# Key rotation with three buffers, another order on GpSimd, and V1's copies spread over four weight chunks

## The chip, the cores and the metric

The kernel runs on the 8 cores of one Trainium2 chip. Each core runs the same program on its own share of the queries; the cores exchange nothing. The metric is device time in microseconds of the slowest core, as the median of several runs. The engines are named as in the profile: PE (matrix engine; PEld is its weight load), DVE (vector engine), ACT (scalar engine), POOL (GpSimd), SP (which issues all DMAs here).

## The reference

A transformer layer on 2048 tokens of width 512. First attention: the four weights are quantised to three levels per group of 128, q, k and v are the products of x with them, q and k are turned by rotary embedding, 16 heads of width 32, causal softmax, output product, residual and layer norm. Then a gated feed-forward with int8 weights (inner width 2048), residual and layer norm.

```python
q, k, v = (split_heads(_bitlinear(x, w)) for w in (w_q, w_k, w_v))
q, k = _apply_rope(q, cos, sin), _apply_rope(k, cos, sin)   # x1*cos - x2*sin, x1*sin + x2*cos
probs = softmax(where(causal, -inf, q @ k.T * scale))
x = _layernorm(x + _bitlinear(merge(probs @ v), w_o))
x = _layernorm(x + ffn(x))
```

## The kernel before

Each core takes every eighth token as its own 256 queries and computes keys and values for all 2048 tokens. Three programs follow each other: `project_program` (quantise the weights, project, rotate, find the maxima of the scores; to about 178 us), `attention_program` (to about 263 us) and `feed_forward_program`. The order on every engine is written out by hand; engines wait on semaphores only. The change touches `project_program` alone.

**Precision.** Products run on fp32r parts: each operand is split into a high part (a copy to fp32r) and a low part (the value less its high part), and a product is three matmuls (high by high, high by low, low by high) for each of four chunks of the inner width.

**Weights.** Twelve weight chunks (four each for v, k, q; `NW`) pass through ACT (magnitude and sign), PE (`mean_magnitudes`), DVE (`scale_and_mask`), POOL (`quantise`), ACT (`high_weights`) and DVE (`low_weights`). ACT's loop over the chunks also does the token high parts (`high_tokens`) and copies V's products out of PSUM (`copy_values`): V0 at chunk 4 and V1, two tiles each, at chunks 8 and 9. PE runs V1's four products in the same stretch, with a `mean_magnitudes` after each.

**Products.** `PRODUCTS` gives the order for PE: v0, v1, k0, q, k1, v2, k2, k3, v3, four tiles each (a tile is 128 rows of a product by 512 tokens, 256 for q). Products from the fifth on share a ring of three PSUM banks; `multiply` waits until the bank's former product has been copied (`values_copied`) or read by the cosine (`cos_done`). The fourth bank holds the shuffled tile.

**Rotation.** For the tile with number u (`TURN`; k0, q, k1, k2, k3: 20 tiles):
- DVE, `swap_and_cosine(u)`: swap the halves of each head into the fourth bank (L650), product with the cosine into `rotated` (L658). Then, for q tiles, `low_tokens(3, g)` (L640, tokens of block 2, which needs ACT's `high_tokens(3)`), or half of the maxima due. Then `by_sine(u)`: product with the sine into `turned` (L666).
- POOL, `add_parts(u)`: add the two in `rotated` (L326).
- ACT, `high(u)`: the high part into `k_hi` or `q_hi` (L530, L536).
- POOL, `low(u)`: the low part into `k_lo` or `q_lo` (L340).
- SP stores both parts of k in DRAM (`store_keys`); attention loads them again into `k_slots`.

`rotated` and `turned` have two buffers each, by u % 2. The cosine of u waits for the high and the low part of u-2, the sine of u for the addition of u-2. On POOL the addition of u stands in front of the low part of u-1. On ACT the high part of u-1 is dealt with at the product behind it, and there behind what that product asks of ACT: `clear_diagonal` (L543, at q3 and k1's first), `place_queries` (L553, at k1's second and third) come before it, `high_tokens(3)` (L516, at the first two q products) after it.

**Maxima.** Beside v2, k2, k3 (and 16 beside v3's second tile) PE computes scores of a block of keys with the core's queries, `max_unit` (L443, with a mask, L448), into two pairs of banks in turn; DVE takes the running maximum, `take_max` (L674 for the first key tile, L678). A unit waits until the maximum of the unit two before has been taken. The first unit also waits for `place_queries`.

Of the kernel before, what the change touches and what calls it, by code (L numbers as in the profile page):

```python
# [5 lines left out]
ALU = mybir.AluOpType  # L6
ACT = mybir.ActivationFunctionType
# [8 lines left out]
P = 128  # L16
# [30 lines left out]
def at_least(eng, sem, value):  # L47

    if value > 0:
        eng.wait_ge(sem, value)  # L50
# [62 lines left out]
def project_program(nc, x_t, xq_t, w_t, rope, rope_q, hidden, parts, v_all, q_hi, q_lo, tail_rows, mask, ident16,  # L113
# [8 lines left out]
    with ExitStack() as ctx:  # L122
        def sb(name, shape, dt):
            return ctx.enter_context(nc.sbuf_tensor("pj_" + name, shape, dt))
# [5 lines left out]
        rope_t = sb("rope_t", [P, 2, 2, BLK], F32)  # L130
        rope_own = sb("rope_own", [P, 2, TQ], F32)
        turned = sb("turned", [P, 2, BLK], F32)
        rotated = sb("rotated", [P, 2, BLK], F32)
        k_hi = sb("k_hi", [P, 2 * G, BLK], F32R)
        k_lo = sb("k_lo", [P, G, BLK], F32R)
        run_max = sb("run_max", [P, G, HG, TQ], F32)
# [40 lines left out]
        def bank_of(r):  # L177

            return r if r < TB else (r - TB) % RING
# [36 lines left out]
        with nc.Block() as block:  # L216
# [87 lines left out]
            @block.gpsimd  # L304
            def _(pool):
                def quantise(n):

                    pool.wait_ge(signed, n + 1)
                    pool.wait_ge(mask_done, n + 1)
                    nc.gpsimd.tensor_tensor(w_abs[:, n % 4, :], w_abs[:, n % 4, :], w_sign[:, n % 4, :],  # L310
                                            ALU.mult).then_inc(quant_done, 1)

                def low_tokens(i, ks):
                    kind, b = X_LOADS[i]
                    for k in ks:
                        pool.wait_ge(x_hi_done, KC * i + k + 1)
                        to, hi = ((xt_lo[:, b % 2, k, :], xt_hi[:, b % 2, k, :]) if kind == "b" else
                                  (xq_lo[:, k, :], xq_hi[:, k, :]))
                        nc.gpsimd.tensor_tensor(to, raw_tokens(i)[:, k, :], hi.bitcast(F32),
                                                ALU.subtract).then_inc(x_lo_by_pool, 1)  # L320

                def add_parts(u):
                    w, _ = tokens(u)
                    pool.wait_ge(cos_done, u + 1)
                    pool.wait_ge(sin_done, u + 1)
                    nc.gpsimd.tensor_tensor(rotated[:, u % 2, 0:w], rotated[:, u % 2, 0:w], turned[:, u % 2, 0:w],  # L326
                                            ALU.add).then_inc(rope_done, 1)

                def low(u):
                    w, _ = tokens(u)  # L330
                    kind, b, g = ROTATED[u]
                    pool.wait_ge(split_hi, u + 1)
                    if kind == "q":
                        to, hi = q_lo[:, g, :], q_hi[:, g, :]
                    else:
                        if b:

                            pool.wait_ge(lo_stored[g], 16 * b)
                        to, hi = k_lo[:, g, :], k_hi[:, (b % 2) * G + g, :]
                    nc.gpsimd.tensor_tensor(to, rotated[:, u % 2, 0:w], hi.bitcast(F32), ALU.subtract).then_inc(split_lo, 1)  # L340

                nc.gpsimd.memset(mean_of[:], 0.5 / QGRP).then_inc(consts, 1)
                nc.gpsimd.memset(ones[:], 1.0).then_inc(ones_set, 1)
                nc.gpsimd.memset(ident[:], 0.0).then_inc(ident_zeroed, 1)
                pool.wait_ge(ident_zeroed, 1)
                nc.gpsimd.affine_select(out=ident[:], in_=ident[:], compare_op=ALU.not_equal, fill=1.0, base=0,
                                        pattern=[[-1, P]], channel_multiplier=1).then_inc(consts, 1)

                nc.gpsimd.memset(tail_rows[:], 0.0).then_inc(tail_step, 1)
                pool.wait_ge(tail_step, 1)  # L350
                nc.gpsimd.affine_select(out=tail_rows[:], in_=tail_rows[:], compare_op=ALU.not_equal, fill=1.0, base=-MROW,
                                        pattern=[[-1, HG]], channel_multiplier=1).then_inc(tail_step, 1)
                nc.gpsimd.memset(neg_max[:].bitcast(F32), 0.0).then_inc(rows_zeroed, 1)
                pool.wait_ge(consts, 2)
                nc.gpsimd.tensor_copy(ident16[:], ident[:]).then_inc(consts, 1)
                for n in range(NW):
                    quantise(n)
                    if n in (2, 3, 4, 5):
                        low_tokens(1, [n - 2])
                    if n in (8, 9):  # L360
                        low_tokens(2, range(2 * (n - 8), 2 * (n - 8) + 2))
                pending = None
                for product in PRODUCTS:
                    u = TURN.get(product)
                    if u is not None:
                        add_parts(u)
                    if pending is not None:
                        low(pending)
                    pending = u
                    if product in (("k", 2, 0), ("k", 2, 1)):  # L370
                        low_tokens(4, range(2 * product[2], 2 * product[2] + 2))

                pool.wait_ge(max_ready, NM)
                pool.wait_ge(split_lo, len(ROTATED))
                for n, (r, h) in enumerate(STACK_BY_POOL):
                    at_least(pool, stacked_by_pool, n)
                    nc.gpsimd.tensor_copy(*stacked(r, h)).then_inc(stacked_by_pool, 1)
# [117 lines left out]
            def _(act):  # L495
# [22 lines left out]
                def copy_values(b, t):  # L518
                    r = NUMBER["v", b, t]
                    act.wait_ge(prod_ready, r + 1)  # L520
                    if b == 2 and t == 0:

                        act.wait_ge(w_lo_done, NW)
                    nc.scalar.activation(v_all[:, b * TB + t, :], ps[:, bank_of(r), :], ACT.Copy).then_inc(values_copied, 1)  # L524

                def high(u):
                    kind, b, g = ROTATED[u]
                    act.wait_ge(rope_done, u + 1)
                    if kind == "q":
                        nc.scalar.activation(q_hi[:, g, :], rotated[:, u % 2, 0:TQ], ACT.Copy).then_inc(split_hi, 1)  # L530
                        return
                    if b >= 2:

                        act.wait_ge(hi_stored[g], 16 * (b - 1))
                        act.wait_ge(max_ready, UNIT[(b - 1) * TB - 1, g] + 1)
                    nc.scalar.activation(k_hi[:, (b % 2) * G + g, :], rotated[:, u % 2, :], ACT.Copy).then_inc(split_hi, 1)  # L536

                def clear_diagonal(gs):

# [18 lines left out]
                for n in range(NW):  # L558
                    if n:
                        if n + KC - 1 < NW:  # L560
                            magnitude_and_sign(n + KC - 1)
                    high_weights(n)
                    if n == 0:
                        high_tokens(0, [2, 3])
                    if n in (1, 2):
                        high_tokens(1, range(2 * n - 2, 2 * n))
                    if n == 4:
                        for t in range(TB):
                            copy_values(0, t)
                    if n in (6, 7):  # L570
                        high_tokens(2, range(2 * (n - 6), 2 * (n - 6) + 2))
                    if n in (8, 9):
                        for t in range(2 * (n - 8), 2 * (n - 8) + 2):
                            copy_values(1, t)
                def place_maxima(g):

                    act.wait_ge(max_back, g + 1)
# [44 lines left out]
            def _(dve):  # L622
# [20 lines left out]
                def swap_and_cosine(u):  # L643
                    r = NUMBER[ROTATED[u]]
                    w, table = tokens(u)
                    kind, b, _ = ROTATED[u]
                    dve.wait_ge(prod_ready, r + 1)

                    at_least(dve, sin_done, u)
                    nc.vector.stream_shuffle(ps[:, TURN_BANK, 0:w], ps[:, bank_of(r), 0:w], swap).then_inc(swapped, 1)  # L650
                    if kind == "q":
                        dve.wait_ge(rope_own_loaded, 16)
                    else:
                        dve.wait_ge(rope_loaded[b % 2], 16 * (b // 2 + 1))

                    at_least(dve, split_hi, u - 1)
                    at_least(dve, split_lo, u - 1)
                    nc.vector.tensor_tensor(rotated[:, u % 2, 0:w], ps[:, bank_of(r), 0:w], table[:, 0, :],  # L658
                                            ALU.mult).then_inc(cos_done, 1)

                def by_sine(u):
# [680 lines left out]
```

## Time and profile before

| | |
|---|---|
| time, median of 3 runs | 339.95 us (339.24 to 341.2) |
| the profiled execution's own time | 342.2 us |
| its span (slowest core; all cores 332.1 to 340.2) | 340.2 us |
| PE busy | 282.7 us (83%) |
| DVE busy | 219.1 us (64%) |
| ACT busy | 141.7 us (42%) |
| POOL busy | 119.1 us (35%) |
| mean granted clock, both dies | 0.939 and 0.941 |

The profile shows one execution on its slowest core. Busy shares are means over stages with different limits, so a stage is read from its own stretch. The granted clock is a share of TensorE's full 2.4 GHz; 0.5 is its lower level.

### The profile page before, as it was taken

What the parts mean: (1) busy time and instruction counts of PE and PEld (TensorE: products, weight loads), DVE (VectorE), ACT (ScalarE), POOL (GpSimd) and SP (SyncE); (2) the same over time, 40 slices, a digit from 0 to 9 for tenths busy, and PEclk for the clock granted to TensorE, in tenths of its full rate; (3) what the DMA queues carried; (4) which work ended last, traced back from release to release, by engine and by line L of the source; (5) the groups of instructions that cost most, each with busy time, mean ns of one, the idle gap of its engine ahead of it and who ended that gap; (6) DMA issues with size and microseconds to landing.
All of it is one profiled execution on the core that took longest, in us unless ns stands there. A gap on an engine that the chain in (4) does not pass through costs nothing. (4 is left out here: it accounts for less than half of the span.)

```text
span 340.2 us, 5332 instructions; the slowest of 8 cores (332.1 to 340.2 us)
## 1 busy us (share of the span) xinstructions
PE 282.7 (83%) x1988; PEld 213.0 (63%) x1988; DVE 219.1 (64%) x336; ACT 141.7 (42%) x231; POOL 119.1 (35%) x112
## 2 busy tenths in 40 slices
PE   0899979749669999898988899985999758999980
PEld 0376658646347776566766566763677448999970
DVE  0696667446478899777566799895599533551115
ACT  2874751147411110143774346664266044533320
POOL 2287374654650038455500430220401011442223
PEclk9999979999969999999997879999699795999997
DMA  6936521344323002239796629999900000000001
GB/s 86 308 131 132 179 69 56 154 129 122 121 80 138 0 17 79 108 112 237 257 214 158 157 68 235 229 217 212 254 31 2 0 0 0 2 1 2 0 2 62
DMA packets 17273, 37.07 MB, mean 109 GB/s; under 512 B 2144, under 2 KB 2656, under 8 KB 17120
## 3 DMA queue, kind: packets, MB, share of 16 engines
q1 hardware_dynamic: 17248, 36.73, 40.7%
q8 instruction: 16, 0.26, 0.3%
q14 instruction: 9, 0.07, 0.1%
HBM read 27.81 MB, written 8.91 MB: 108 GB/s over the span
## 5 line engine op out<-in xcount | busy, mean ns | idle before, releaser
L951 ACT ACTIVATE at_probs<-ps 128x1024 f32<-128x1024 f32 (+7 forms) x64 | 38.3, 624 | 31.8 <-PE ps L859 31.2
L975 DVE TENSOR_TENSOR at_acc<-at_probs,at_acc 128x960 f32<-128x960 f32 (+14 forms) x60 | 48.6, 809 | 4.6 <-ACT at_probs L951 0.9
L326 POOL TENSOR_TENSOR pj_rotated<-pj_rotated,pj_turned 128x512 f32<-128x512 f32 (+1 forms) x20 | 23.5, 1174 | 58.7 <-DVE pj_turned L666 58.7
L678 DVE TENSOR_TENSOR pj_run_max<-ps,pj_run_max 128x960 f32<-128x960 f32 (+14 forms) x60 | 39.9, 686 | 6.3 <-PE ps L448 5.6
L443 PE MATMUL ps<-q_diag,pj_k_hi 128*128 128x256 f32 (+8 forms) x100 | 29.1, 358 | 10.3 <-DVE pj_run_max L674 5.1
L401 PE MATMUL ps<-wv_hi,xt_hi 128*128 128x512 f32 x64 | 30.7, 479 | 3.5 <-ACT v_all L524 2.0
L536 ACT ACTIVATE pj_k_hi<-pj_rotated 128x512 fp32r<-128x512 f32 x16 | 10.1, 631 | 50.6 <-POOL pj_rotated L326 50.6
L401 PE MATMUL ps<-xt_hi,wk_hi 128*128 128x512 f32 x64 | 28.5, 446 | 2.8 <-issue 2.6
L443 PEld LDWEIGHTS ps<-q_diag,pj_k_hi 128*128 128x128 f32 x100 | 18.9, 193 | 17.7 <-DVE pj_run_max L678 8.1
L1246 DVE SCALAR_TENSOR_TENSOR v_all<-ps,s_gu,v_all 128x256 f32<-128x256 f32 x16 | 7.7, 483 | 31.7 <-PE ps L1149 30.1
L1125 POOL TENSOR_TENSOR ff_fuse_lo<-v_all,ff_fuse_hi 128x256 fp32r<-128x256 f32 x16 | 15.0, 937 | 36.8 <-ACT ff_fuse_hi L1201 36.8
L819 POOL TENSOR_TENSOR at_w_abs<-at_w_abs,at_w_scale 128x512 f32<-128x512 f32 x4 | 5.7, 1416 | 61.8 <-DVE at_w_abs L983 61.8
L401 PE MATMUL ps<-wv_lo,xt_hi 128*128 128x512 f32 x64 | 26.0, 407 | 0.0
L401 PE MATMUL ps<-wv_hi,xt_lo 128*128 128x512 f32 x64 | 25.8, 403 | 0.0
L401 PE MATMUL ps<-xt_lo,wk_hi 128*128 128x512 f32 x64 | 25.1, 392 | 0.0
L401 PE MATMUL ps<-xt_hi,wk_lo 128*128 128x512 f32 x64 | 25.1, 392 | 0.0
L310 POOL TENSOR_TENSOR v_all<-v_all,pj_run_max 128x512 f32<-128x512 f32 x12 | 17.0, 1417 | 22.8 <-DVE v_all L629 22.7
L386 PE MATMUL ps<-v_all,mean_of 128*128 128x512 f32 x24 | 15.0, 737 | 9.6 <-ACT v_all L500 9.6
L875 PE MATMUL ps<-at_probs,v_all 128*32 128x256 f32 (+15 forms) x512 | 22.9, 299 | 0.0
L658 DVE TENSOR_TENSOR pj_rotated<-ps,pj_rope_t 128x512 f32<-128x512 f32 x16 | 11.0, 689 | 16.4 <-POOL pj_k_lo L340 14.1
L340 POOL TENSOR_TENSOR pj_k_lo<-pj_rotated,pj_k_hi 128x512 fp32r<-128x512 f32 x16 | 20.5, 1287 | 0.0
L524 ACT ACTIVATE v_all<-ps 128x512 f32<-128x512 f32 x16 | 9.2, 594 | 27.0 <-PE ps L401 26.9
(165 smaller groups left out, 685.6 us busy)
## 6 DMA issues: line engine op xcount, KB each, us to landing
parts<-pj_k_hi SPq DMA_DIRECT2D x16, 256.0 KB, 2.4
parts<-pj_k_lo SPq DMA_DIRECT2D x16, 256.0 KB, 2.2
xt_hi<-parts SPq DMA_DIRECT2D x15, 256.0 KB, 9.7
xt_lo<-parts SPq DMA_DIRECT2D x15, 256.0 KB, 9.7
v_all<-w_t SPq DMA_DIRECT2D x12, 256.0 KB, 7.9
x_raw<-x_t SPq DMA_DIRECT2D x6, 512.0 KB, 5.9
w_i<-w_ffn SPq DMA_DIRECT2D x4, 768.0 KB, 12.5
wk_hi<-parts SPq DMA_DIRECT2D x9, 256.0 KB, 9.8
```

Source lines behind the costliest of these rows:

```text
L310: nc.gpsimd.tensor_tensor(w_abs[:, n % 4, :], w_abs[:, n % 4, :], w_sign[:, n % 4, :], ALU.mult).then_inc(quant_done, 1)
L326: nc.gpsimd.tensor_tensor(rotated[:, u % 2, 0:w], rotated[:, u % 2, 0:w], turned[:, u % 2, 0:w], ALU.add).then_inc(rope_done, 1)
L340: nc.gpsimd.tensor_tensor(to, rotated[:, u % 2, 0:w], hi.bitcast(F32), ALU.subtract).then_inc(split_lo, 1)
L386: nc.tensor.matmul(ps[:, 4 + n % 4, :], mean_of[:], w_abs[:, n % 4, :], start=True, stop=True).then_inc(mean_ready, 1)
L401: last = nc.tensor.matmul(to, lhs, rhs, start=(k == 0 and n == 0), stop=(k == KC - 1 and n == 2))
L443: nc.tensor.matmul(to, keys, q_diag[:, g, n * heads:(n + 1) * heads, TQ - made:], start=True, stop=False)
L658: nc.vector.tensor_tensor(rotated[:, u % 2, 0:w], ps[:, bank_of(r), 0:w], table[:, 0, :], ALU.mult).then_inc(cos_done, 1)
L678: nc.vector.tensor_tensor(there, here, there, ALU.max).then_inc(max_taken, 1)
L875: last = nc.tensor.matmul(ps_y[rows, g % 2, 0, seen(e)], v_all[:, j, g * P + h * HD:g * P + (h + 1) * HD], probs[:, e % PR, h, seen(e)], s ...
L951: nc.scalar.activation(to, here[:, :, :, seen(e)], ACT.Exp, scale=SCALE).then_inc(exp_done, 1)
L975: nc.vector.tensor_tensor(a, p, a, ALU.add).then_inc(added, 1)
L1125: nc.gpsimd.tensor_tensor(fuse_lo[:, o % 2, :], fuse[:, o % 2, :], fuse_hi[:, o % 2, :].bitcast(F32), ALU.subtract).then_inc(fuse_lo_done, 1)
```

## The change

1. `rotated` gets a third buffer; its index is u % 3 everywhere, and the cosine of u waits for the high and low part of u-3 (written `split_hi`, `split_lo` of u-2). `turned` keeps two.
2. On POOL, the low part of the tile before now stands in front of the addition, not behind it.
3. ACT copies one tile of V1 at each of the weight chunks 6, 7, 8 and 9, not two at 8 and two at 9.

```diff
-        rotated = sb("rotated", [P, 2, BLK], F32)
+        rotated = sb("rotated", [P, 3, BLK], F32)
...
                 for product in PRODUCTS:
                     u = TURN.get(product)
+                    if pending is not None:
+                        low(pending)
                     if u is not None:
                         add_parts(u)
-                    if pending is not None:
-                        low(pending)
                     pending = u
                     if product in (("k", 2, 0), ("k", 2, 1)):
                         low_tokens(4, range(2 * product[2], 2 * product[2] + 2))
...
-                    if n in (8, 9):
-                        for t in range(2 * (n - 8), 2 * (n - 8) + 2):
-                            copy_values(1, t)
+                    if 6 <= n <= 9:
+                        copy_values(1, n - 6)
...
-                    at_least(dve, split_hi, u - 1)
-                    at_least(dve, split_lo, u - 1)
-                    nc.vector.tensor_tensor(rotated[:, u % 2, 0:w], ps[:, bank_of(r), 0:w], table[:, 0, :],
+                    at_least(dve, split_hi, u - 2)
+                    at_least(dve, split_lo, u - 2)
+                    nc.vector.tensor_tensor(rotated[:, u % 3, 0:w], ps[:, bank_of(r), 0:w], table[:, 0, :],
                                             ALU.mult).then_inc(cos_done, 1)
```

In `add_parts`, `low` and `high` the diff changes only the index of `rotated` in the same way.

## Rows read from the trace of the kernel before

**Rows 1.** Busy time by stretch: engines, granted clock, DMA share, GB/s.
```profile
45.00:49.40 4.40, 4.40 (x12) 3.49 (x13) 3.29 (x5) 1.45 (x3) 3.71 (x4) 0.61 0.14 15
57.00:97.00 40.00, 26.93 (x135) 20.70 (x133) 22.13 (x48) 16.19 (x23) 21.97 (x21) 0.95 0.37 125
97.00:100.80 3.80, 3.80 (x15) 2.52 (x14) 2.90 (x4) 1.12 (x2) 2.55 (x3) 0.58 0.00 0
131.00:158.20 27.20, 23.12 (x120) 16.32 (x119) 20.87 (x42) 7.21 (x8) 16.00 (x13) 1.00 0.45 133
158.20:178.00 19.80, 18.16 (x110) 14.29 (x108) 12.73 (x25) 13.70 (x14) 6.88 (x6) 1.00 0.86 232
```

**Rows 2.** Waits from 57 to 96 us: total us, times, longest.
```profile
DVE pj_rotated L658 <- POOL pj_k_lo L340: 12.1, 6, 2.2
```

**Rows 3.** Timeline of DVE: start, duration, operation, idle time before it.
```profile
56.05 0.68 DVE L666 TENSOR_TENSOR pj_turned<-ps,pj_rope_t 128x512 f32<-128x512 f32 x1
...
61.58 0.69 DVE L658 TENSOR_TENSOR pj_rotated<-ps,pj_rope_t 128x512 f32<-128x512 f32 x1 [1.99 <-POOL pj_k_lo L340]
...
94.55 0.69 DVE L658 TENSOR_TENSOR pj_rotated<-ps,pj_rope_t 128x512 f32<-128x512 f32 x1 [1.93 <-POOL pj_k_lo L340]
95.16 2.34 DVE L674 COPY pj_run_max<-ps 128x1024 f32<-128x1024 f32 x2
```

**Rows 4.** Timeline of POOL, k0 and q.
```profile
56.87 1.29 POOL L326 TENSOR_TENSOR pj_rotated<-pj_rotated,pj_turned 128x512 f32<-128x512 f32 x1 [3.34 <-DVE pj_turned L666]
58.90 1.29 POOL L326 TENSOR_TENSOR pj_rotated<-pj_rotated,pj_turned 128x512 f32<-128x512 f32 x1 [0.74 <-DVE pj_turned L666]
60.15 1.29 POOL L340 TENSOR_TENSOR pj_k_lo<-pj_rotated,pj_k_hi 128x512 fp32r<-128x512 f32 x1
...
75.84 0.74 POOL L340 TENSOR_TENSOR q_lo<-pj_rotated,q_hi 128x256 fp32r<-128x256 f32 x1
```

**Rows 5.** Timeline of PE, the first, third and fifth maximum unit.
```profile
88.44 0.73 PE L443 MATMUL ps<-q_diag,pj_k_hi 128*128 128x512 f32 x2 [0.32 <-ACT q_diag L553]
...
96.43 1.17 PE L443 MATMUL ps<-q_diag,pj_k_hi 128*128 128x480 f32 x2 [5.09 <-DVE pj_run_max L674]
...
100.78 0.57 PE L443 MATMUL ps<-q_diag,pj_k_hi 128*128 128x448 f32 x2
```

**Rows 6.** Waits from 120 to 160 us.
```profile
DVE pj_rotated L658 <- POOL pj_k_lo L340: 6.2, 6, 1.3
PE ps L443 <- DVE pj_run_max L678: 4.4, 6, 0.9
```

**Rows 7.** Timeline of all engines at V1's last product.
```profile
45.00 0.50 PE L401 MATMUL ps<-wv_hi,xt_hi 128*128 128x512 f32 x1 [2.02 <-ACT v_all L524]
...
47.62 0.67 DVE L635 TENSOR_TENSOR q_diag<-v_all,q_diag 128x512 fp32r<-128x512 f32 x1
...
47.84 1.60 POOL L310 TENSOR_TENSOR v_all<-v_all,pj_run_max 128x512 f32<-128x512 f32 x1 [0.69 <-DVE v_all L629]
...
53.56 0.63 ACT L505 ACTIVATE q_diag<-v_all 128x512 fp32r<-128x512 f32 x1 [2.81 <-POOL v_all L310]
```

**Rows 8.** Waits of the whole span, ACT's for the weights' low parts.
```profile
ACT v_all L500 <- DVE wk_lo L635: 2.6, 3, 0.9
```

**Rows 9.** Timeline of ACT: high parts, clears and placings.
```profile
58.19 0.63 ACT L536 ACTIVATE pj_k_hi<-pj_rotated 128x512 fp32r<-128x512 f32 x1 [4.00 <-POOL pj_rotated L326]
...
75.92 0.42 ACT L530 ACTIVATE q_hi<-pj_rotated 128x256 fp32r<-128x256 f32 x1 [2.14 <-POOL pj_rotated L326]
76.24 1.99 ACT L543 ACTIVATE q_diag<-pj_neg_max 128x1024 fp32r<-128x1024 f32 x2
...
82.57 2.15 ACT L553 ACTIVATE q_diag<-q_hi 32x1024 fp32r<-32x1024 f32 x2
```

**Rows 10.** Timeline of all engines, a stretch of the weight chunks.
```profile
24.70 1.61 POOL L310 TENSOR_TENSOR v_all<-v_all,pj_run_max 128x512 f32<-128x512 f32 x1 [0.19 <-DVE v_all L629]
...
25.16 1.70 DVE L635 TENSOR_TENSOR wv_lo<-v_all,wv_hi 128x512 fp32r<-128x512 f32 x1
```

More of the change, by code:

```diff
@@ L325, in add_parts @@
                     pool.wait_ge(sin_done, u + 1)
-                    nc.gpsimd.tensor_tensor(rotated[:, u % 2, 0:w], rotated[:, u % 2, 0:w], turned[:, u % 2, 0:w],
+                    nc.gpsimd.tensor_tensor(rotated[:, u % 3, 0:w], rotated[:, u % 3, 0:w], turned[:, u % 2, 0:w],
                                             ALU.add).then_inc(rope_done, 1)
@@ L339, in low @@
                         to, hi = k_lo[:, g, :], k_hi[:, (b % 2) * G + g, :]
-                    nc.gpsimd.tensor_tensor(to, rotated[:, u % 2, 0:w], hi.bitcast(F32), ALU.subtract).then_inc(split_lo, 1)
+                    nc.gpsimd.tensor_tensor(to, rotated[:, u % 3, 0:w], hi.bitcast(F32), ALU.subtract).then_inc(split_lo, 1)
                 nc.gpsimd.memset(mean_of[:], 0.5 / QGRP).then_inc(consts, 1)
@@ L529, in high @@
                     if kind == "q":
-                        nc.scalar.activation(q_hi[:, g, :], rotated[:, u % 2, 0:TQ], ACT.Copy).then_inc(split_hi, 1)
+                        nc.scalar.activation(q_hi[:, g, :], rotated[:, u % 3, 0:TQ], ACT.Copy).then_inc(split_hi, 1)
                         return
@@ L535, in high @@
                         act.wait_ge(max_ready, UNIT[(b - 1) * TB - 1, g] + 1)
-                    nc.scalar.activation(k_hi[:, (b % 2) * G + g, :], rotated[:, u % 2, :], ACT.Copy).then_inc(split_hi, 1)
+                    nc.scalar.activation(k_hi[:, (b % 2) * G + g, :], rotated[:, u % 3, :], ACT.Copy).then_inc(split_hi, 1)
                 def clear_diagonal(gs):
```

## The prediction

> **What bounds the kernel now.** I read the cores first: eight spans, no die apart from the other; the page shows the slowest core. Then the busy time by stretch [rows 1]. Between 57 and 97 us no engine is full: PE is busy 26.93 us of 40, DVE and POOL about 22 each. Such a stretch is set by a loop of waits. The waits of that stretch [rows 2] name it: DVE's cosine product waits 12.1 us for POOL's low part of k tiles, and it waits for the q tiles' low parts besides.
>
> The timelines show the loop turning [rows 3, 4]. The cosine of tile u needs the buffer of tile u-2, so it waits for low(u-2); POOL runs low(u-2) only behind add(u-1); add(u-1) waits for the sine of u-1, which comes behind the cosine of u-1. One turn for a 512-wide tile: cosine to sine 0.60 (94.55 to 95.16 is the same step on DVE), sine 0.68, hand-over to POOL 0.14 (56.05+0.68 to 56.87), add until the next POOL operation can start 1.25 (58.90 to 60.15), low 1.29, hand-over to DVE 0.14 (60.15+1.29 to 61.58). Sum 4.10 us. DVE's own work for such a tile is 0.60 shuffle, 0.60 cosine, 0.68 sine and about 0.12 between: 2.0 us.
>
> PE is ahead of it all: its banks come free by cosines. The loop ends where DVE, after the cosine of the last k1 tile at 94.55, takes the first maximum at 95.16 [rows 3]; the third maximum unit on PE had waited 5.09 us for that [rows 5], and PE then runs at a granted clock of 0.58 until 100.8 [rows 1], near the lower of its two levels, 1.2 GHz. From 131 to 158 PE is busy 23.12 of 27.2 us [rows 1]; what it lacks is waiting for DVE's maxima (4.4 us), and DVE itself waits 6.2 us for low parts [rows 6].
>
> **V1's copies.** Today PE cannot start V1's last product until ACT, at weight chunk 8, copies the first: a gap of 2.02 us, then a clock of 0.61 over that product [rows 7, 1]. Moved to chunk 6, the copy stands two of ACT's chunks earlier, so the product starts as PE gets free, at 42.98 (45.00 less 2.02), and is through by 46.3 at full clock (4.4 us less the share that the clock of 0.61 took, and the matmul of the means: 3.3). A copy costs ACT about 0.58 wherever it stands; at the head of the chunks behind 6 and 7 ACT waits up to 0.9 us for DVE [rows 8], so the two are hidden there; uncovered they would cost 1.2. What is late next: the last q weight chunk. POOL's product of chunk 10 runs 47.84 to 49.44 and doesn't move. DVE finishes the subtraction at 47.62 and can do its two operations of chunk 11 at once, to 49.5; POOL's product is then through at 51.0 to 51.3, and ACT's high part starts there instead of at 53.56 [rows 7], where it ended a wait of 2.81. That brings DVE's first shuffle forward by 2.3 to 2.5 us. Bounds: 0, if that chunk is held elsewhere, and 2.5. I take 2.3.
>
> **The rotation.** With three buffers the cosine of u needs low(u-3); the sine still needs add(u-2), as `turned` keeps two. With low(u-1) in front of add(u) there is a new wait: POOL stands until ACT has made the high part of u-1, and add(u) is queued behind it. POOL's turn: add 1.28, hand-over to ACT 0.03 (56.87+1.29 to 58.19 [rows 4, 9]), ACT 0.63, hand-over back, low 1.25. ACT to POOL isn't shown in this place; by the nearest hand-overs it is 0.03 to 0.14; I take 0.06, nearer to ACT's other one. Sum 3.25 us (3.22 to 3.33), 0.85 under 4.10, and DVE is no longer inside it.
>
> Worked forward on the old time axis (the 2.3 comes off at the end), adds of k0: 56.87, 60.13, 63.38, 66.63. The second is 1.2 later than now (58.90). DVE reaches the first cosine of q near 63.6 (low of k0's second tile ends at 63.42, and 0.14) and then its low token part, which needs ACT's high tokens; those stand behind the high part of k0's last tile (67.94 to 68.57), so DVE waits there some 5 us and `x_lo` starts near 69.1. This wait takes the place of the one removed, and only in q. In that place POOL runs low until 69.90. A DVE operation with both inputs in SBUF and a POOL operation don't overlap in this trace: at 24.70 POOL's product took 1.61 beside such a DVE operation, and DVE's at 25.16 took 1.70 [rows 10], against 1.29 and 0.68 for operations of that size that run alone [rows 3, 4]. So `x_lo` ends at 70.55, and add of q0 starts at 71.05.
>
> The Trainium skill, page "SBUF — State Buffer", section "SBUF: two separate sides", says it as a rule: DVE and GpSimd share a port pair as an exclusive lock, and a DVE operation with two SBUF inputs blocks against a GpSimd operation that reads SBUF. It speaks against a change that lets both run at once; the trace agrees [rows 10]. By it only the four `x_lo` operations here are hit, and the total comes out as below; without it, 0.7 us better.
>
> From there POOL's adds (0.70 until the next can start, 256 wide [rows 4]) follow at 72.97, 74.89 and 77.12 with ACT's high parts (0.42) and its two clears (1.99 for two [rows 9]) in the loop. ACT sets it now: high of q3 at 78.15, first pair of place_queries 78.66, high of k1's first tile at 80.75, second pair 81.4 to 83.5 (2.15 each [rows 9]). The first maximum unit starts behind that pair: 83.55 instead of 88.44 [rows 5]. PE may come later: it has no free bank from about 67 to 71.8 and may fall to the lower clock, then reaching the unit at 84.3. DVE's cosine of k1's last tile needs low of k1's first (81.44+1.28+0.14=82.9) and its own product, 83.0 to 84.4; so the first maximum is taken at 84.45 to 85.2. I take 84.8: 10.4 us before 95.16.
>
> **Restart.** From PE's third maximum unit to its fifth it takes 4.35 us now (96.43 to 100.78 [rows 5]), at the clock of 0.58. Without the 5 us gap, DVE's maxima of 1.17 each and the sine between set it: about 2.9. Gain 1.4; bounds 0 and 1.6.
>
> **k2 and k3.** The cosine's wait for low (6.2 us) goes: low(u-3) is done a tile ago. POOL has 3.25 us of work per tile where a tile lasts 5 (27.2 us hold a little over five), and keeps up also with the two pairs of `xt_lo` in k2. PE then loses its 4.08 idle us (27.2 less 23.12); DVE is busy 20.87 us there, less than PE's 23.12 [rows 1], so PE sets it. I take 4.1; bounds 0 (DVE and PE wait for each other in small pieces) and 4.4.
>
> Edits without cost: the third buffer itself, and the DMAs. SP's order is the same; the stores of k come earlier with their tiles. Stores of low parts go out one step sooner relative to the add.
>
> **Sum.** 2.3 + 10.4 + 1.4 + 4.1 = 18.2 us. The profiled execution took 342.2 us (span 340.2, 2.0 around it): 324.0. It lies 2.25 over the median of 339.95, so the median comes to 321.7.
>
> **Rivals.**
> - ACT in the loop is dearer than I think: the clears and placings fall wholly between high parts, and `x_lo` later. Four such operations of about 1 us more: 321.7 + 4.1 = 325.8. For it: POOL now stands behind ACT. Against: ACT is busy 16.19 of 40 us there.
> - DVE and PE lock in k2 and k3, and the 4.1 us isn't got: 325.8. For: two maximum banks only. Against: DVE has 2.2 us less work there than PE (20.87 and 23.12 [rows 1]).
> - The keys' loads end later than the shortened work: the DMA share is 0.86 from 158.2 to 178 [rows 1]. If loads come forward by only 14 of 18 us, PE waits 4: 325.7. Against: stores, and so loads, come forward with the low parts.
> - Slower: the hand-over from ACT to POOL. At 0.9 instead of 0.06 POOL's turn is the old 4.10 and DVE is held as now; from there each 0.1 costs 2.0 us over 20 tiles. At 1.1 the loop loses 4, the copies give 2.3 back: 342. Against: every hand-over in these rows is 0.03 to 0.14.
> - The change doesn't do what it says: the sine, kept by two `turned` buffers and one shuffle bank, holds DVE as the cosine did: about 339.5. Against: add(u-2) ends a whole low and add before it is wanted.
>
> **Chances and range.** Forecast 0.62 (its own range 319 to 324.5); dear ACT 0.14; DVE and PE 0.10; key loads 0.08; slower 0.03; no effect 0.03. The three middle ones reach to 326, two of them together to 330. Low end: the loop 11, copies 2.5, restart 1.6, k2 and k3 4.4: 19.5, so 320.4, and 3 us for the spread of the cores (332.1 to 340.2 us). I set 317.5 to 327.5. Below 0.5%, 1.7 us, a measurement of this kernel can't tell a difference from none. Faster 0.93, same 0.03, slower 0.04.
>
> **What would show it.** Right: in the waits, cosine <- low all but gone, and POOL's low <- ACT's high in its place; adds in k1 3.25 us apart; DVE's first maximum between 82 and 83; full clock at that point; V1's last product without a gap; PE nearly full in k2 and k3. Wrong: DVE still stops at the cosine or sine, or the stretch ends earlier and attention begins with a wait for `k_slots`.

## The result and the profile after

The changed kernel takes 324.96 us (median of 4 runs, 323.25 to 326.62) against 339.63 in the same session: a ratio of 0.956, 95% interval 0.950 to 0.962. That is 14.7 us; 18.2 were forecast. The profiled execution took 325.4 us, its slowest core spans 323.5 us. Some executions fall into a slower state, so times, means over executions and ratios from here on leave out runs more than 1.5% above the fastest of their kernel, unless the text names all runs. In the code of the changed kernel every line behind V1's copies (from L575 of the kernel before on) has a number one lower: the cosine is L657, the sine L665, the token low part L639.

First the stretches on the slowest core; columns as in [rows 1].

```profile
41.80:45.40 3.60, 3.60 (x16) 2.63 (x15) 2.68 (x5) 2.77 (x7) 3.55 (x4) 1.00 0.01 2
...
60.00:66.00 6.00, 2.67 (x22) 2.46 (x21) 0.64 (x2) 1.76 (x4) 4.52 (x5) 0.91 0.43 165
66.00:70.00 4.00, 1.28 (x3) 1.12 (x4) 3.71 (x9) 1.91 (x5) 2.45 (x4) 0.50 0.55 154
70.00:75.00 5.00, 5.00 (x19) 3.99 (x19) 4.76 (x13) 4.50 (x7) 3.42 (x5) 0.83 0.30 92
...
115.00:141.00 26.00, 25.70 (x141) 19.08 (x139) 24.16 (x49) 8.22 (x9) 19.63 (x16) 1.00 0.57 159
```

V1's last product (the 41.8 row; it starts at 41.83, without a gap) runs at full clock now. In k2 and k3 (the 115 row, a stretch of them as the 131 row of [rows 1] was) PE is busy 25.70 of 26 us where it was 23.12 of 27.2. But there is a new hole: from 60 to 70 PE has hardly anything to do, and its clock falls to 0.50, the lower level.

POOL's timeline shows the new turn, with the wait for ACT in front of each low part:

```profile
53.73 1.29 POOL L326 TENSOR_TENSOR pj_rotated<-pj_rotated,pj_turned 128x512 f32<-128x512 f32 x1 [3.34 <-DVE pj_turned L665]
55.76 1.30 POOL L340 TENSOR_TENSOR pj_k_lo<-pj_rotated,pj_k_hi 128x512 fp32r<-128x512 f32 x1 [0.74 <-ACT pj_k_hi L536]
57.02 1.29 POOL L326 TENSOR_TENSOR pj_rotated<-pj_rotated,pj_turned 128x512 f32<-128x512 f32 x1
59.05 1.29 POOL L340 TENSOR_TENSOR pj_k_lo<-pj_rotated,pj_k_hi 128x512 fp32r<-128x512 f32 x1 [0.74 <-ACT pj_k_hi L536]
60.31 1.30 POOL L326 TENSOR_TENSOR pj_rotated<-pj_rotated,pj_turned 128x512 f32<-128x512 f32 x1
```

Additions follow each other by 3.29 us. DVE's timeline has its waits in other places:

```profile
60.48 0.42 DVE L657 TENSOR_TENSOR pj_rotated<-ps,pj_rope_own 128x256 f32<-128x256 f32 x1 [0.27 <-POOL pj_k_lo L340]
66.05 1.34 DVE L639 TENSOR_TENSOR xt_lo<-x_raw,xt_hi 128x512 fp32r<-128x512 f32 x1 [5.15 <-ACT xt_hi L516]
...
78.62 0.01 DVE L649 LOAD_MASK_SELECT ps<-ps  x1 [0.84 <-PE ps L401]
...
82.54 2.49 DVE L673 COPY pj_run_max<-ps 128x1024 f32<-128x1024 f32 x2
```

The cosine waits 0.27 us once where it waited some 2 us each time [rows 3], 12.1 us in all [rows 2]. The 5.15 us wait for the token high parts is the new one; at 78.62 DVE waits for PE. The first maximum comes at 82.54, 30.8 us behind the first shuffle (51.70). PE's timeline says why DVE had to wait for it:

```profile
68.72 0.77 PE L401 MATMUL ps<-xt_hi,wk_hi 128*128 128x512 f32 x1 [6.05 <-issue]
...
72.95 0.40 PE L401 MATMUL ps<-xt_hi,wk_hi 128*128 128x512 f32 x1
...
75.69 0.39 PE L401 MATMUL ps<-xt_hi,wk_hi 128*128 128x512 f32 x1
...
81.81 0.61 PE L443 MATMUL ps<-q_diag,pj_k_hi 128*128 128x512 f32 x2
...
84.38 0.59 PE L443 MATMUL ps<-q_diag,pj_k_hi 128*128 128x480 f32 x2
...
86.93 0.57 PE L443 MATMUL ps<-q_diag,pj_k_hi 128*128 128x448 f32 x2
```

It stands 6.05 us without a free bank (the profile names no releaser; the bank it takes is the one that the cosine of q's second tile, at 68.20, has read) and then computes the larger part of k1's first product at the lower clock: 4.23 us, from 68.72 to 72.95, where the second takes 2.74, to 75.69. From the third maximum unit to the fifth it now takes 2.55 us, not 4.35 [rows 5].

Which core is slowest differs from execution to execution, so I also read marks on all eight cores of each profiled execution. Means of eight cores in us; "attention" runs from the first exponential added up to the first layer norm, with its longest core in brackets:

| kernel | first shuffle at | to first maximum | to first negated maximum | to attention | attention (longest) | whole span (slowest) |
|---|---|---|---|---|---|---|
| before | 52.8 | 40.3 | 73.8 | 13.4 | 90.2 (94.0) | 334.9 (340.2) |
| changed | 50.8 | 31.2 | 67.3 | 13.8 | 91.3 (95.4) | 318.6 (323.5) |
| e1, V1's copies | 49.6 | 40.3 | 74.1 | 13.7 | 89.8 (94.0) | 331.8 (334.5) |
| e2, rotation | 52.3 | 31.7 | 67.3 | 13.8 | 91.3 (95.1) | 320.6 (323.7) |
| e3, order | 53.4 | 32.0 | 67.1 | 13.7 | 89.7 (91.1) | 320.3 (321.6) |
| e4, buffer | 53.2 | 27.0 | 67.3 | 13.4 | 91.1 (96.3) | 316.6 (321.5) |
| e6, loads late | 49.8 | 31.5 | 67.3 | 13.7 | 89.9 (92.1) | 316.7 (319.1) |
| e7, tokens first | 50.4 | 29.1 | 68.2 | 13.5 | 91.9 (96.9) | 317.3 (320.7) |
| e8, combined | 50.2 | 25.9 | 67.4 | 13.7 | 88.9 (92.5) | 310.2 (313.9) |
| e9, longer hand-over | 50.8 | 36.0 | 67.8 | 13.7 | 89.9 (94.2) | 322.4 (327.9) |

From before to after the mean core gains 2.0, 9.1 and 6.5 us in the first three columns and loses 0.4 and 1.1 in the next two: 16.3 in all. Each row is one execution. The first shuffle alone moves by several us from core to core; attention is 89.7 to 91.9 us on the mean core of the kernels here whose loads are issued as before, so a difference of 1.1 is within what such kernels differ by.

One thing that makes attention longer is seen on the slowest core's PE and on SP, which issues the loads:

```profile
211.85 1.23 PE L853 MATMUL ps<-q_diag,xt_hi 100*128 100x256 f32 x4 [1.86 <-DMA xt_hi<-parts]
...
219.86 1.22 PE L853 MATMUL ps<-q_diag,xt_lo 100*128 100x256 f32 x4 [2.43 <-DMA xt_lo<-parts]
```

```profile
197.63 3.33 SPq L810 DMA_DIRECT2D s_dn<-s_down  x1
201.01 5.10 SPq L109 DMA_DIRECT2D xt_hi<-parts  x3
206.15 4.53 SPq L109 DMA_DIRECT2D xt_lo<-parts  x3
```

PE waits for keys of the last head group. SP needs 5.10 and 4.53 us to issue loads that take 1.25 elsewhere: the transfers in front of them, among them the feed-forward's weights, still fill the queue. The kernel before had this too, on its slowest core (a wait of 3.11 us at 237); in the profiled executions PE waited for keys in attention on two of its eight cores, 5.3 us added up, and on five of the changed kernel's, 13.5 us.

### The profile page after: what moved, and what is told of

It is laid out like the page before. It is cut to its first block and busy times, and to the rows that moved or that the text cites. A ratio compares the mean times of both kernels' runs of the same rounds, so it can differ in the third digit from the quotient of the medians.

```text
span 323.5 us, 5331 instructions; the slowest of 8 cores (312.8 to 323.5 us)
## 1 busy us (share of the span) xinstructions
PE 278.8 (86%) x1988; PEld 212.9 (66%) x1988; DVE 218.1 (67%) x336; ACT 142.0 (44%) x231; POOL 119.1 (37%) x112
## 5 line engine op out<-in xcount | busy, mean ns | idle before, releaser
L401 PE MATMUL ps<-wv_hi,xt_hi 128*128 128x512 f32 x64 | 30.0, 469 | 1.2 <-DVE wv_lo L634 1.2
L1245 DVE SCALAR_TENSOR_TENSOR v_all<-ps,s_gu,v_all 128x256 f32<-128x256 f32 x16 | 7.7, 484 | 31.7 <-PE ps L1148 30.1
L443 PE MATMUL ps<-q_diag,pj_k_hi 128*128 128x256 f32 (+8 forms) x100 | 27.6, 343 | 0.9 <-DVE pj_run_max L677 0.5
L401 PE MATMUL ps<-wv_hi,xt_lo 128*128 128x512 f32 x64 | 25.1, 392 | 0.0
L401 PE MATMUL ps<-wv_lo,xt_hi 128*128 128x512 f32 x64 | 25.0, 391 | 0.0
L340 POOL TENSOR_TENSOR pj_k_lo<-pj_rotated,pj_k_hi 128x512 fp32r<-128x512 f32 x16 | 20.7, 1291 | 10.6 <-ACT pj_k_hi L536 10.6
L874 PE MATMUL ps<-at_probs,v_all 128*32 128x256 f32 (+15 forms) x512 | 23.9, 308 | 0.1
L386 PE MATMUL ps<-v_all,mean_of 128*128 128x512 f32 x24 | 14.7, 714 | 9.0 <-ACT v_all L500 9.0
L853 PE MATMUL ps<-q_diag,xt_hi 100*128 100x256 f32 x80 | 17.2, 348 | 4.6 <-PEq L216 2.1
L853 PE MATMUL ps<-q_diag,xt_lo 100*128 100x256 f32 x80 | 15.2, 316 | 3.9 <-DMA xt_lo<-parts 2.4
## 6 DMA issues: line engine op xcount, KB each, us to landing
xt_lo<-parts SPq DMA_DIRECT2D x15, 256.0 KB, 10.4
```

The source lines that it names most:

```text
L340: nc.gpsimd.tensor_tensor(to, rotated[:, u % 3, 0:w], hi.bitcast(F32), ALU.subtract).then_inc(split_lo, 1)
L401: last = nc.tensor.matmul(to, lhs, rhs, start=(k == 0 and n == 0), stop=(k == KC - 1 and n == 2))
L443: nc.tensor.matmul(to, keys, q_diag[:, g, n * heads:(n + 1) * heads, TQ - made:], start=True, stop=False)
L853: nc.tensor.matmul(banks[:, h // 2, h % 2, :], k_slots[slot_of(s)][0:NROW, h, (j % TB) * P:(j % TB + 1) * P], q_stack[0:NROW, g, h, :], st ...
L874: last = nc.tensor.matmul(ps_y[rows, g % 2, 0, seen(e)], v_all[:, j, g * P + h * HD:g * P + (h + 1) * HD], probs[:, e % PR, h, seen(e)], s ...
```

## The experiments

**e1: V1's copies alone.**

```diff
-                    if n in (8, 9):
-                        for t in range(2 * (n - 8), 2 * (n - 8) + 2):
-                            copy_values(1, t)
+                    if 6 <= n <= 9:
+                        copy_values(1, n - 6)
```

> The kernel before with V1's copies at weight chunks 6 to 9 and nothing else. Theory: the gap in front of V1's last product goes and the first shuffle comes 1.2 to 2.5 us earlier on each core; everything behind it shifts by that: 337.3 us against 339.6, ratio 0.993, and the stretch from the first shuffle to the first maximum stays 40.3 us. Rival: the rotation loop, which runs on POOL, takes the gain back, or the last weight chunk is held elsewhere: 339.6.

Measured: 339.9 us against 339.5, ratio 1.000 (0.994 to 1.005). The first shuffle comes 3.2 us earlier than in the profile before; over all thirteen profiled executions it comes at 50.2 us with the moved copies and at 52.9 without. Over the executions the mean core is 1.6 us faster (332.8 against 334.4), but the slowest core of an execution is as slow as before (337.4 and 337.5). The front works as forecast and the time doesn't show it, though its interval, which reaches down by 1.9 us, doesn't exclude a gain as small as the mean core's.

**e2: the rotation's two parts alone** (the whole diff without the one of e1).

> Three buffers and the new order on POOL, V1's copies as before. Theory: all of the change but the 2.3 us of the front: about 327 us, ratio 0.963; from the first shuffle to the first maximum 30.9 us instead of 40.3. Rival: the two parts need each other, so that this alone gives 10 us or less: 330 or more.

Measured: 324.08 us, ratio 0.954 (0.947 to 0.960); 31.7 us to the first maximum. The rotation alone gives all of the measured gain; the intervals of this and the whole change overlap.

**e3: the order alone**, with two buffers:

```diff
+                    if pending is not None:
+                        low(pending)
                     if u is not None:
                         add_parts(u)
-                    if pending is not None:
-                        low(pending)
```

> The low part in front of the next addition on POOL, but two buffers as before. Theory: POOL's turn of 3.25 us counts, and DVE is one tile less ahead: the cosine waits for a low part that is no longer behind the next addition. From the first shuffle to the first maximum about 32 us, in all 328 us, ratio 0.966. Rival: without the third buffer DVE is held as before: 339, and 40 us for that stretch.

Measured: 325.67 us, ratio 0.957 (0.948 to 0.966), and 32.0 us to the first maximum on all eight cores. The loop of 4.10 is broken by the order alone: the additions of k0 are 3.29 us apart here too, though DVE still waits for low parts. With the order in place the third buffer adds 0.3 us (31.7 in e2).

**e4: the third buffer alone**, with the old order (and the index of `rotated` as in the whole change):

```diff
-        rotated = sb("rotated", [P, 2, BLK], F32)
+        rotated = sb("rotated", [P, 3, BLK], F32)
...
-                    at_least(dve, split_hi, u - 1)
-                    at_least(dve, split_lo, u - 1)
+                    at_least(dve, split_hi, u - 2)
+                    at_least(dve, split_lo, u - 2)
```

> Three buffers, with the addition in front of the low part of the tile before, as in the kernel before. Theory: the cosine of u waits for a low part one tile further back, so the loop of 4.10 us spans two tiles, POOL does add and low back to back (2.5 us a tile) and never stands behind ACT: from the first shuffle to the first maximum about 29 us, 2 less than with the new order; in all 325.4 us without V1's copies, ratio 0.958. Rival: the new order is what frees POOL, and the buffer alone gives half or less: 332 or more.

Measured: five runs from 318.27 to 324.25 us, median 323.30; the ratio of 0.941 (0.929 to 0.953) rests on the lowest two, 318.27 and 321.61. So the time doesn't set it apart from e2, and what speaks is the marks: 27.0 us to the first maximum on all eight cores, 2 better than expected and 4.6 better than with the new order on top (e2). The profiled execution, of 323.3 us, is long by one core's attention (96.3 us), which comes behind these marks. POOL's timeline of its slowest core:

```profile
58.03 1.30 POOL L340 TENSOR_TENSOR pj_k_lo<-pj_rotated,pj_k_hi 128x512 fp32r<-128x512 f32 x1
59.29 1.28 POOL L326 TENSOR_TENSOR pj_rotated<-pj_rotated,pj_turned 128x512 f32<-128x512 f32 x1
60.54 1.30 POOL L340 TENSOR_TENSOR pj_k_lo<-pj_rotated,pj_k_hi 128x512 fp32r<-128x512 f32 x1
61.80 1.30 POOL L326 TENSOR_TENSOR pj_rotated<-pj_rotated,pj_turned 128x512 f32<-128x512 f32 x1
...
66.51 1.75 POOL L340 TENSOR_TENSOR pj_k_lo<-pj_rotated,pj_k_hi 128x512 fp32r<-128x512 f32 x1
...
68.92 1.20 POOL L340 TENSOR_TENSOR q_lo<-pj_rotated,q_hi 128x256 fp32r<-128x256 f32 x1
```

and DVE's beside it:

```profile
66.14 0.96 DVE L640 TENSOR_TENSOR xt_lo<-x_raw,xt_hi 128x512 fp32r<-128x512 f32 x1
...
68.73 0.78 DVE L640 TENSOR_TENSOR xt_lo<-x_raw,xt_hi 128x512 fp32r<-128x512 f32 x1
```

Additions are 2.51 us apart, with no wait between; the one behind the low part needs nothing of ACT. So k0's last tile, and the token high parts that stand behind it on ACT, come earlier; DVE waits 1.92 us for them, not 5.15, and PE's gap is 1.31 us, with the clock at 1.00 (the stretch of this core that holds the gap, 65 to 70 us):

```profile
65.00:70.00 5.00, 3.69 (x17) 3.08 (x17) 4.25 (x14) 2.47 (x5) 4.17 (x4) 1.00 0.50 172
```

The two low parts at 66.51 and 68.92 start while DVE is at a token low part and take 1.75 and 1.20 us where such ones alone take 1.30 and 0.74: here the shared port rule of the Trainium skill ("SBUF — State Buffer", "SBUF: two separate sides") is seen from POOL's side, and the trace agrees.

**e5 and e6: three of the feed-forward's weight loads, the residual's tokens and the scales issued behind attention's last key load**, in the kernel before (e5) and in the changed one (e6):

```diff
                     load_keys(sp, s, parts, k_slots, k_loaded)
-                    n = s - NS
-                    if n < w_ffn.shape[0]:
-                        sp.dma_start(w_i8[:, n], w_ffn[n]).then_inc(io_loaded, 16)
...
+                    if s == NS:
+                        sp.dma_start(w_i8[:, 0], w_ffn[0]).then_inc(first_loaded, 16)
+                sp.dma_start(x_res[:], x_own).then_inc(io_loaded, 16)
+                for n in range(1, w_ffn.shape[0]):
+                    sp.dma_start(w_i8[:, n], w_ffn[n]).then_inc(io_loaded, 16)
...
-                        dve.wait_ge(io_loaded, 16 * (w_ffn.shape[0] + 3))
+                        dve.wait_ge(first_loaded, 16)
```

> The kernel before with three of the four feed-forward weight loads, the residual's tokens and the scales issued behind attention's last key load; the first cast of a weight waits for its own load alone. Theory: the slowest core of an execution is the one whose key loads are held up behind those transfers; without them attention takes 82.6 us on all cores instead of up to 88, the slowest core gets 3 to 4 us faster and the mean core 1.5: 336.5 us, ratio 0.988. Rival: the slowest core is slow for its clock, and the loads only look late: 339.6 or slower.

> The changed kernel with the same loads issued later. Theory: what the change lost behind its own stretch (attention 1 us longer on the mean core, nearly 2 on the slowest) was lost to those transfers: 320.5 us, ratio to the kernel before 0.943, and the spread of the cores falls from 10 us to 5. Rival: attention is longer because of the clock; then 325 as now.

Measured: e5 337.2 us against 340.3, ratio 0.992 (0.987 to 0.998); e6 321.2 us, ratio 0.948 (0.940 to 0.955), 3.8 us under the changed kernel, which was measured in another session and whose interval overlaps. In both no core waits for keys in attention. SP of one core of e6:

```profile
199.86 1.25 SPq L109 DMA_DIRECT2D xt_hi<-parts  x3
201.76 1.25 SPq L109 DMA_DIRECT2D xt_lo<-parts  x3
...
213.87 0.43 SPq L805 DMA_DIRECT2D x_res<-x_own  x1
```

So the loads were in the way in both kernels: about 3 us before, 3.8 after; the difference, what the change could have lost by them, is under 1 us and not clear of noise. The rival isn't quite dead either: in e5 one core's attention still takes 94.1 us without any wait for keys, at a granted clock of 0.84 in it, where the shortest takes 86.7 at 0.92. The slowest core is picked by the loads and by the clock.

**e7: token high parts first**, in the changed kernel, on ACT:

```diff
+                    if product in (("q", 0, 0), ("q", 0, 1)):
+                        high_tokens(3, range(2 * i, 2 * i + 2))
                     if pending is not None:
                         high(pending)
                     pending = u
-                    if product in (("q", 0, 0), ("q", 0, 1)):
-                        high_tokens(3, range(2 * i, 2 * i + 2))
```

> The changed kernel, but ACT makes the high part of the tokens of block 2 in front of the high part of the rotated tile, at the first two q products. Theory: DVE no longer stands 5.2 us at the first q tile and PE keeps its clock; ACT's clears and placings then set the first maximum: first shuffle to first maximum 29.5 us instead of 30.9, in all 323.5 us, ratio 0.952. Rival: that wait lies beside POOL's work and ACT's and costs nothing: 30.9 us and 325.

Measured: 321.29 us, ratio 0.949 (0.937 to 0.961), an interval that overlaps the changed kernel's; 29.1 us to the first maximum on every core. The slowest core, whose first shuffle is 3.3 us earlier than in the changed kernel's profile, in the stretch where the changed kernel stood still, and its PE:

```profile
60.00:64.00 4.00, 2.69 (x16) 2.21 (x15) 3.35 (x9) 1.68 (x3) 3.26 (x4) 1.00 0.45 166
64.00:72.00 8.00, 8.00 (x37) 6.64 (x36) 7.35 (x18) 5.60 (x9) 5.41 (x9) 1.00 0.73 237
```

```profile
62.19 0.47 PE L401 MATMUL ps<-xt_hi,wk_hi 128*128 128x512 f32 x1 [1.31 <-issue]
...
76.65 0.81 PE L443 MATMUL ps<-q_diag,pj_k_hi 128*128 128x512 f32 x2 [2.63 <-ACT q_diag L553]
```

The gap in front of k1's first product is 1.31 us here and the clock stays at 1.00; on four of the eight cores, with gaps of 2.1 to 2.8 us, it falls. On all eight PE then waits for ACT's second placing, 1.0 or 2.6 us, so ACT sets the first maximum, as expected. The wait that took the place of the removed one cost 2 us up to the first maximum; 0.9 of them are lost again in the maxima (68.2 against 67.3).

**e8, e10 and e11: combined.** e8 and e11 have the third buffer with the old order, V1's copies as in e1, tokens first as in e7 and loads late as in e6; e10 is the same without V1's copies.

> Three buffers, the addition in front of the low part as in the kernel before, V1's copies at chunks 6 to 9, token high parts first at the first two q products, and the feed-forward's loads late. Theory: the first maximum 26 us behind the first shuffle, attention 82.6 us: core mean 311, in all 315 us, ratio 0.927. Rival: what one part gives the next loses, as with V1's copies, and it stays where three buffers alone were: 320 to 322, ratio 0.941 to 0.945.

> The combined kernel of the run before with V1's copies back at chunks 8 and 9. Theory: V1's copies are worth their 1.8 us of the mean core wherever the slowest core isn't picked out by late key loads: 317.5 us against 315.7, core mean 312.8 against 311.0. Rival: the earlier start is lost in the slowest core here as well: 315.7.

> The combined kernel once more, beside the one without V1's copies. Theory: 315.7 us, ratio 0.931, 1.8 us below the other. Rival: the two are the same within 0.5 us.

Measured: e8 315.71 us, ratio 0.931 (0.924 to 0.939); e11 315.26, ratio 0.927 (0.922 to 0.932); e10 316.59, ratio 0.928 (0.921 to 0.934). The combined kernel is over 5 us under e6 and e7, measured in its session, so the rival (320 to 322) is out. V1's copies are worth 1.3 us by the medians and 1.9 on the mean core (310.8 against 312.7), but the intervals overlap: by time alone undecided.

**e9: a longer way from ACT to POOL**, in the changed kernel, one more copy of 512 columns in front of each high part (its buffer and its semaphore are left out here):

```diff
                     act.wait_ge(rope_done, u + 1)
+                    nc.scalar.activation(unused[:], rotated[:, u % 3, :], ACT.Copy).then_inc(unused_done, 1)
+                    act.wait_ge(unused_done, u + 1)
```

> The changed kernel with one more ACT copy of 512 columns in front of each high part, so that POOL stands about 0.7 us longer behind ACT at each of the 20 tiles. Theory: only the turns up to k1's first tile lie on the path to the first maximum (four of k0, four of q, one of k1); from there DVE runs ahead and the hand-over is free. First shuffle to first maximum 36.5 us instead of 30.9, the maxima's stretch 67.3 us as now, in all 330.5 us. Rival: POOL's turn sets the pace in k1, k2 and k3 too: 20 times 0.7, 339 us, and the maxima's stretch 73 us or more.

Measured: 328.58 us, ratio 0.967 (0.962 to 0.972); 36.0 us to the first maximum on every core, 67.8 for the maxima. POOL's waits for ACT on one core (46 to 150 us), total, times, longest:

```profile
POOL pj_k_lo L341 <- ACT pj_k_hi L539: 19.9, 14, 1.6
```

In the changed kernel they are 10.6 us in 14 waits. The maxima's stretch grows by 0.5 us only: in k2 and k3 POOL's turn can grow by 0.7 us for next to nothing, and the 4.8 us come ahead of the first maximum. That up to there exactly the nine turns of the expectation count isn't shown.

## Why the prediction was right, and where it missed

- **The time.** 324.96 us lies in the range, but a little outside the forecast's own 319 to 324.5, and nearer to the 325.7 and 325.8 of three rivals than to 321.7. The time alone doesn't tell them apart; the marks do. ACT was not dearer: the token low part, which that rival has late, starts at 69.19 us on the old axis, against 69.1 forecast. DVE and PE did not lock: k2 and k3 gave more than forecast. The keys' loads cost 1.0 us more of waits per core in the profiled executions, not 4.
- **The loop.** POOL's turn was forecast at 3.25 us and is 3.29; the hand-over from ACT to POOL, bounded by 0.03 and 0.14, is 0.08 (55.05+0.63 to 55.76). That DVE is out of the loop is shown by its waits for low parts, 0.27 us in place of 12.1; that POOL's turn with the wait for ACT now sets the pace up to the first maximum, by e9, which lengthens that wait and moves the first maximum by 4.8 us. Put on the old time axis (3.14 us later, by the first addition), the additions of q stand at 71.01, 72.96, 74.91 and 77.12; forecast were 71.05, 72.97, 74.89 and 77.12. The second pair of placings, forecast at 81.4, stands at 81.5.
- **The term that was mis-sized: the first maximum.** 10.4 us were taken; it was 9.1 on the mean core. The placings are on time, and PE starts k1's first product at 71.86 on the old axis, forecast at 71.8; that the gap ahead of it is 6.05 us and not 4.8 means only that PE came to it earlier (e2's gaps are 4.8 us, and its first maximum is no earlier). But that product loses 1.5 us to the lower clock, and the first unit starts at 84.95, behind the 84.3 that I had set for this case. PE's products of k1 set the end, and DVE waits for them. e7 lets PE start k1 earlier and gets 2 us. That the first maximum comes at 82.54, inside the 82 to 83 that I had named as a sign, is luck: on this core the front came 3.14 us earlier in place of 2.3, and on the old axis it is 85.68, outside the 84.45 to 85.2.
- **Restart, k2 and k3.** 5.5 us were forecast, 6.5 measured on the mean core. The restart gave 1.8 of them (1.4 forecast); PE is full in k2 and k3 as said.
- **V1's copies.** 2.3 us earlier was right for the front (2.0 on the mean core, 3.2 in e1, 2.7 over all profiled executions), and the step missed in the time: e1's median is no lower, and its interval excludes the 2.3 us, if barely. I summed along one core; the metric takes the slowest of eight, and which core that is depends on attention too.
- **"Edits without cost ... the DMAs".** I put the DMAs at nothing. In the two profiled executions attention is 1.1 us longer on the mean core after the change, with waits for keys on five cores instead of two, 1.0 us more per core. That the change causes this isn't shown: e3, which has its order and the same early loads, has 89.7 us, less than the 90.2 before. The rival on key loads had the right resource and the wrong place: I looked for the wait at attention's start, and it stands at the last head group, behind the feed-forward's loads. That the waits come from these loads is shown by e5 and e6.
- **The order on POOL.** I counted the new wait behind ACT as the price of the change and found it cheap. I didn't weigh it against the third buffer alone, which breaks the same loop without that wait: e4 shows that the order costs 4.6 us of the stretch to the first maximum. Of the two parts each alone removes the loop (e3, e4); up to the first maximum both together are worse than the buffer alone.

The terms add up on the mean core: 18.2 forecast; 0.3 less in front, 1.3 less at the first maximum, 1.0 more in the maxima, 0.4 and 1.1 lost behind: 16.1, and 16.3 measured. The median moved 14.7. The rest, some 1.6 us, is the difference between one execution and many and between the slowest core and the mean one: the mean core of the kernel before was at 334.4, 333.7 and 334.7 us in three later sessions, not 334.9, and at 318.7 over the four runs of the changed kernel. What stays open is how much of V1's gain reaches the slowest core.

## What to carry to other kernels

Write a loop of waits out as a sum, then ask of each edit alone whether it breaks it: a buffer more and another order can do the same work, and the order may bring a wait of its own. Follow the new waits one engine further than the one that waits: here DVE's wait for ACT kept PE's banks occupied, and in the gap PE's clock fell. Where the slowest of several cores counts, forecast the mean core and say apart what picks the slowest.

## What the runs showed of the hardware

- SP took 5.10 us to issue three loads that took 1.25 once the feed-forward's loads stood behind them (e6): transfers in front show up as long issues, before the wait on the consumer.
- After 6.05 us without a matmul PE's clock was granted at 0.50 of 2.4 GHz, the lower level, and from 75 to 82 us it was back at 1.00; gaps of 1.3 to 1.4 us (e4) left it at 1.00 on all eight cores. A gap of 2.8 us in the same place (e3) was followed by a fall on five of the eight cores and by none on three.
- A POOL operation that started while DVE was at an operation with two SBUF inputs took 1.75 us for 1.30 and 1.20 for 0.74 (e4); where POOL started first (65.58 in the changed kernel) it took its usual 1.27, and DVE, at 66.05, 1.34 for 0.68. Beside DVE's cosine and sine, which have one input in PSUM, POOL took its usual 1.3.
